# Placing the F32R operands first in on-chip memory instead of last

**Profiler page.** The page is one execution under the profiler, slowest core; times in us unless marked ns, Lnnn a source line. Parts: engine busy times, 40 slices in busy tenths (PEclk is TensorE's granted clock), DMA queues, the critical chain, the costliest instruction groups (busy, mean ns, idle before and its releaser), DMA issues.

```text
span 423.4 us, 5242 instructions
## 1 busy us (share of the span) xinstructions
PE 413.1 (98%) x1864; PEld 339.5 (80%) x1864; DVE 288.6 (68%) x422; ACT 249.0 (59%) x405; POOL 76.9 (18%) x131
## 2 busy tenths in 40 slices
PE   8999999999999999999999999999999999999992
PEld 7888887888888887778888788888878888877881
DVE  5776896685389768683748746566847376478865
ACT  6736553596894777665836447664644866444421
POOL 3260000030012230000026040004431002710121
PEclk9999999999999999999999999999999999999997
DMA  7773566484356222000001410000140001101002
GB/s 264 275 297 103 185 238 194 151 284 164 99 168 205 100 101 100 0 2 0 2 26 50 177 73 0 2 0 26 54 144 2 1 1 19 81 2 50 25 27 99
DMA packets 12846, 40.12 MB, mean 95 GB/s; under 512 B 2322, under 2 KB 2322, under 8 KB 11796
## 3 DMA queue, kind: packets, MB, share of 16 engines
q1 hardware_dynamic: 12820, 39.78, 27.2%
HBM read 34.53 MB, written 5.24 MB: 94 GB/s over the span
## 4 chain that ended last, share of the span: by engine, by line
PE 91%; DVE 4%; ACT 2%; issue 2%; POOL 1%; DVEq 0%; POOLq 0%
PE bank L1450 36%; PE bank L1298 25%; PE bank L1377 19%; PE bank L1345 2%; PE bank L1381 2%; PE bank L1285 1%; DVE work L1066 1%; PE bank L1307 1%; PE bank L1357 1%; PE bank L1472 1%; PE bank L1319 1%; PE bank L1405 1%; PE bank L1469 1%; DVE raw L1161 0%; ACT h_h L756 0%
## 5 line engine op out<-in xcount | busy, mean ns | idle before, releaser
L1377 PE MATMUL bank<-x_h,mb_h 128*128 128x512 f32 x128 | 50.3, 393 | 0.0
L1450 PE MATMUL bank<-h_h,stage_h 128*128 128x512 f32 x128 | 50.2, 392 | 0.0
L1377 PE MATMUL bank<-x_l,mb_h 128*128 128x512 f32 x128 | 49.9, 389 | 0.0
L1377 PE MATMUL bank<-x_h,mb_l 128*128 128x512 f32 x128 | 49.8, 389 | 0.0
L1450 PE MATMUL bank<-h_h,stage_l 128*128 128x512 f32 x128 | 49.8, 389 | 0.0
L1450 PE MATMUL bank<-h_l,stage_h 128*128 128x512 f32 x128 | 49.8, 389 | 0.0
L509 POOL TENSOR_TENSOR corr<-var,newton_a 128x2 f32<-128x2 f32 (+2 forms) x12 | 8.0, 669 | 140.3 <-DVE var L1136 139.6
L1377 PEld LDWEIGHTS bank<-x_h,mb_h 128*128 128x128 f32 x128 | 24.0, 188 | 5.4 <-issue 0.2
L1377 PEld LDWEIGHTS bank<-x_h,mb_l 128*128 128x128 f32 x128 | 24.0, 188 | 5.2 <-issue 0.2
L1450 PEld LDWEIGHTS bank<-h_h,stage_h 128*128 128x128 f32 x128 | 24.0, 188 | 5.2 <-issue 0.2
L1450 PEld LDWEIGHTS bank<-h_l,stage_h 128*128 128x128 f32 x128 | 24.0, 188 | 5.2 <-issue 0.2
(11 more groups left out here) (241 smaller groups left out, 1075.9 us busy)
## 6 DMA issues: line engine op xcount, KB each, us to landing
raw<-in_ent SPq DMA_DIRECT2D x24, 512.0 KB, 4.3
work<-in_ent SPq DMA_DIRECT2D x8, 512.0 KB, 4.4
raw<-in_path SPq DMA_DIRECT2D x6, 512.0 KB, 4.0
raw<-in_xr SPq DMA_DIRECT2D x3, 1024.0 KB, 4.8
out<-raw SPq DMA_DIRECT2D x12, 256.0 KB, 2.5
fold<-in_ap SPq DMA_DIRECT2D x8, 256.0 KB, 5.2
amp<-in_xt SPq DMA_DIRECT2D x2, 1024.0 KB, 5.2
path_t<-in_xt SPq DMA_DIRECT2D x2, 1024.0 KB, 5.8
```

The lines of the kernel that those rows point to most:

```text
L1377: nc.tensor.matmul(dst, a[:, k, c], v[:, k, :], start=k == 0 and n == 0, stop=False)
L1450: last = nc.tensor.matmul(dst, a, v, start=k == 0 and p == 0, stop=k == KT - 1 and p == 2)
```

**Timings so far.**

- median of 3 runs: 426.13 us (425.3 to 426.43)
- profiled execution: 425.3 us, span 423.4 us
- mean granted TensorE clock: 0.994 of full speed
- TensorE matmul (PE) busy: 413.1 us, 98%, 1864 instructions
- TensorE weight load (PEld) busy: 339.5 us, 80%
- VectorE (DVE) busy: 288.6 us, 68%
- ScalarE (ACT) busy: 249.0 us, 59%
- GpSimd (POOL) busy: 76.9 us, 18%
- HBM read and written: 34.53 MB and 5.24 MB

**Task.**

```
c   = x @ W.T + ((x @ A[idx].T) @ Bm[idx].T) * scalings[idx]
amp = sigmoid(c @ amp_w + amp_b);  ph = tanh(c @ ph_w + ph_b) * pi
h   = (cos(ph) + sin(ph)) * amp
for l in 0, 1:
    ent = (h @ ent_w[l] + ent_b[l]) @ ent_pw[l] + ent_pb[l]        # 512 -> 2048 -> 512
    h   = layer_norm(h + ent) * ln3_g[l] + ln3_b[l]
    t   = sum over p in 0, 1 of (h @ path_w[l, p] + path_b[l, p]) * (cos(phase[l, p]) + sin(phase[l, p]))
    h   = layer_norm(h + t) * ln4_g[l] + ln4_b[l]
out = x + h
```

**Patch.** The lines that allocate the tensors are put in another order. Their names, shapes and types and everything that uses them stay. The F32R tensors now stand ahead of most others: stage_h and stage_l first, then fold, bias, the stacks of the adapters, then mb, x, h and z, and behind these the other large fp32 tensors and the small ones.

```diff
+        stage_h = sb("stage_h", [P, STAGES, KT, D], F32R)
+        stage_l = sb("stage_l", [P, STAGES, KT, D], F32R)
         fold = sb("fold", [P, KT, 2 * D])
         bias = sb("bias", [P, STAGES, D])
+        a_stack = sb("a_stack", [P, B * KT, 4, RANK], F32R)
+        p_stack = sb("p_stack", [P, T], F32R)
         a_raw = sb("a_raw", [P, B, KT * RANK])
+        q_stack = sb("q_stack", [P, 2 * D], F32R)
         path_t = sb("path_t", [P, KT, D])
         col = sb("col", [P, NCOLS])
         ident = sb("ident", [P, P])
+
+        mb_h = sb("mb_h", [P, KT, 2 * D], F32R)
+        mb_l = sb("mb_l", [P, KT, 2 * D], F32R)
+        x_h = sb("x_h", [P, KT, T], F32R)
+        x_l = sb("x_l", [P, KT, T], F32R)
+        h_h = sb("h_h", [P, KT, T], F32R)
+        h_l = sb("h_l", [P, KT, T], F32R)
+        z_h = sb("z_h", [P, KT, T], F32R)
+        z_l = sb("z_l", [P, KT, T], F32R)
+
         amp = sb("amp", [P, KT, T])
         work = sb("work", [P, NT, D])
         mod = sb("mod", [P, 2, D])
         raw = sb("raw", [P, 3, 2 * D])
+
         idx_i = sb("idx_i", [P, B], I32)
         ones = sb("ones", [P, P])
         ones_r = sb("ones_r", [P, P], F32R)
...
         root = sb("root", [P, 16])
         corr = sb("corr", [P, 16])
         rstd = sb("rstd", [P, 16])
-        a_stack = sb("a_stack", [P, B * KT, 4, RANK], F32R)
-        p_stack = sb("p_stack", [P, T], F32R)
-        q_stack = sb("q_stack", [P, 2 * D], F32R)
-        x_h = sb("x_h", [P, KT, T], F32R)
-        x_l = sb("x_l", [P, KT, T], F32R)
-        h_h = sb("h_h", [P, KT, T], F32R)
-        h_l = sb("h_l", [P, KT, T], F32R)
-        z_h = sb("z_h", [P, KT, T], F32R)
-        z_l = sb("z_l", [P, KT, T], F32R)
-        mb_h = sb("mb_h", [P, KT, 2 * D], F32R)
-        mb_l = sb("mb_l", [P, KT, 2 * D], F32R)
-        stage_h = sb("stage_h", [P, STAGES, KT, D], F32R)
-        stage_l = sb("stage_l", [P, STAGES, KT, D], F32R)
```

**Forecast.** The prediction took TensorE to bound the kernel, through the spacing of its matmuls, and expected that spacing to stay: 426.1 + 0 = 426 us. It predicted 426.0 us, range 421 to 429.

**Outcome.** The kernel now needs 1.1% more time.

The changed kernel took 430.44 us (median of 5 runs, 430.14 to 430.85) against 425.78 us for the kernel before in 5 runs. The medians differ by 4.7 us. The ratio over all fast runs is 1.0113, with a 95% interval of [1.0102, 1.0125]: slower, and outside the predicted range of 421 to 429 us.

A forecast was written before the change was run, and what follows sets the result against it.

The forecast's parts named there:

- What bounds the kernel: Whole kernel: TensorE, busy 413.1 of 423.4 us with about 2 us of waits; only its matmul spacing can move the time.
- VectorE does not mind the start: 128x512 results in h_h, h_l and fold: 0.69, 0.70 and 0.70 us with the two starts, so the start does not matter.
- Two details of its addresses: Allocation: every F32R tensor 32 bytes past a multiple of 64 before, on one after; fp32 tensors on multiples of 64 either way.
- A gain of 23 us: Some 1,740 wide TensorE matmuls: without a 32 byte offset cost they give back 23 us, to 403 us; chance one in eight.
- the 13.3 ns: Each wide TensorE matmul: time beyond 213.3 ns for 512 columns, taken as a fixed cost that stays.
- The slower side, 431 us: Wide matmuls: reads meet VectorE and ScalarE writes, 3 ns on each of 1,740, 5 us, to 431 us; slower given 0.22.

**Why the prediction was wrong.**

**The cause.** The change moved the stage weights and the h, z and x tensors, whose columns stream against them, to starts that differ by 64 bytes modulo 256; before, every F32R tensor started at the same place modulo 256. With that difference a matmul of 128x128 weights by 512 columns is spaced 233.3 ns and not 226.7. With 64 bytes of padding ahead of mb_h the changed order took 426.0 us and the kernel before 426.06, and 48 of its stage products took 10.92 us again (10.88 before the change, 11.20 after it). With 64 bytes ahead of stage_h alone the old order took 430.07 us. So the whole loss goes and comes with that difference alone.

**What bounds the kernel: right.** The prediction said that only the spacing of the matmuls can move the time, since TensorE is busy for 98% of the span and hardly waits. The loss is in that spacing: 576 matmuls of the first three stages by 6.67 ns are 3.84 us, and the fourth stage, the slices and the early products make up the rest.

**VectorE does not mind the start: right for the starts compared.** The prediction took this from three instructions that write h_h, fold and h_l. They had 0.69, 0.70 and 0.70 us before and after.

Two details of its addresses were off as well: ones_r stays 32 bytes past a multiple of 64 after the change, and ones, an fp32 tensor, is there in both kernels. Few matmuls use them.

**A gain of 23 us, had the 32 byte offset caused the 13.3 ns that each matmul takes beyond the 213.3 ns of its 512 columns: it did not come.** The prediction gave it one chance in eight. No placement tried brought a matmul under 226.7 ns. The 13.3 ns stayed in every kernel here, at the full granted clock. What they are is open; it was not tried. The Trainium skill, page "TensorE: Matmul & The Clock Gate", section "Back-to-back issue gap", gives 518 cycles, 216 ns, for an isolated gap of 512 columns; the trace here, with F32R operands and new weights each time, shows 226.7 ns, and that decides.

**The slower side, 431 us: the number was near by luck, the mechanism was not the one at work.** The prediction had the new places make TensorE's reads meet the writes of VectorE and ScalarE, 3 ns on all 1,740 wide matmuls. Instead 6.67 ns fell on the 576 of three stages. The 24 early products of a stage tensor by mb also came 233.3 ns apart, in a stretch of 5.60 us in which VectorE was busy for 1.48 us and ScalarE for 0.69. And with the stage tensors alone moved by 64 bytes, while everything that VectorE and ScalarE write in the batches stayed in its place, the kernel took 430.07 us. What has to agree is where the tensors start that TensorE itself reads as weights and as columns. The Trainium skill, page "SBUF — State Buffer", section "A bandwidth-pool intuition that's wrong (but worth ruling out)", says that TensorE has a second, independent read port for weight loads. These runs do not bear out that the two never hold each other up: where one tensor starts against the other changed the spacing by 6.67 ns. How the memory brings that about is not shown.

**What to carry to other kernels.**

When a kernel is bound by matmuls that load new weights each time, write down the start of every TensorE operand in its partition modulo 256 bytes and keep weights and columns equal (shown here for F32R operands and 512 columns alone); a small tensor of odd size between them is enough to lose 3% of each such matmul, and a few bytes of padding give it back. An absolute alignment is not what to look for. And when a change is "only addresses", ask what is the same in all rows before, because that is what the rows cannot price.

**What was not expected of the hardware.**

- Starts of weights and columns that differ by 32, 64 or 128 bytes cost 6.67, 6.67 and 5.8 ns of a 128x128 by 512 F32R matmul (48 in 11.20, 11.20 and 11.16 us against 10.88); differences of 256 and 512 bytes cost nothing (10.88 us). Distances between were not run.
- With a difference of 64 bytes it matters which of the two is ahead. The fourth stage has the stage tensors as columns and z or x as weights. Moving the stage tensors by 64 bytes cost it about 0.1 us per 48, a third of what the first three stages lost. Moving them by 32 bytes cost it about 0.3 us and by 128 bytes about 0.3 us, as much as the others (22.31, 22.51 and 22.44 us for the 96 of both kinds against 21.88, less the 0.32, 0.32 and 0.28 us that the first kind lost). Whether the role or the sign of the difference decides is not shown, as the two change together here.
- A matmul's own pair does not settle its spacing. In the changed kernel p_stack and q_stack start alike, and so do x and mb on either side of them, but the first two are 64 bytes from the others. The distance from the start of the product of p_stack by q_stack to the start of the fourth matmul behind it is 0.93 us, and that of the next four 0.91:

```profile
210.16 0.40 PE L1381 MATMUL bank<-p_stack,q_stack 128*128 128x512 f32 x1
...
211.09 0.39 PE L1377 MATMUL bank<-x_h,mb_h 128*128 128x512 f32 x1
...
212.00 0.39 PE L1377 MATMUL bank<-x_h,mb_l 128*128 128x512 f32 x1
```

  In the kernel before, the same four distances are 0.91 us:

```profile
208.33 0.39 PE L1381 MATMUL bank<-p_stack,q_stack 128*128 128x512 f32 x1
...
209.24 0.39 PE L1377 MATMUL bank<-x_h,mb_h 128*128 128x512 f32 x1
```

  The kernel with mb moved by 64 bytes agrees: there the matmul of p_stack by q_stack, which stands among products with mb, lasts 394 ns, and 390 in the kernel with 128 bytes ahead of stage_h alone, where mb agrees with x. So the neighbours' starts count too. Which of them, and how many matmuls later it is felt, no run isolated. The first row is of the former kernel, the second, in a fence of its own, of the latter (groups by form):

```profile
L1383 PE MATMUL bank<-p_stack,q_stack 128*128 128x512 f32 x32 | 12.6, 394 | 0.0
```

```profile
L1382 PE MATMUL bank<-p_stack,q_stack 128*128 128x512 f32 x32 | 12.5, 390 | 0.0
```
